# Weight requests moved ahead of conversions, the last head's sum on TensorE, and another order of the first four units of the output projection

## The edit

Four things are moved:

1. GpSimd requests Q and K weights of head h+2 together, before the five conversions of its round, instead of after two and four of them.
2. In the last head TensorE multiplies the exponentials with a matrix of ones into banks 2 and 7 (32 matmuls) in place of VectorE's accumulation, its split into two bfloat16 parts and the four matmuls over them. The value products of that head go to banks 5 and 6 instead of 3 and 4, and its scores use two banks instead of four.
3. The first four units of the output projection run in the order (tile 0, half 0), (tile 1, half 0), (tile 0, half 1), (tile 1, half 1).
4. The queue that loads the residual rows first waits for the four parts of the output weights' first half.

```diff
-    def sc_bank(m):
-        mm = m - 32 * (NH - 1)
-        return m % 2 if mm < 0 else (0, 1, 5, 6)[mm % 4]
+    def pv_bank(h):
+        return 3 if h < NH - 1 else 5
...
+    UNITS = [(0, 0), (1, 0), (0, 1), (1, 1)] + [(u // 2, u % 2) for u in range(4, 16)]
...
@@ pe_pv
-            if h > 0:
+            if h == NH - 1:
+                t.wait_ge(sem.act_ev, 6 * NH)
+                t.wait_ge(sem.dve_mq, NH)
+                t.wait_ge(sem.dve_sin, 6 * NH)
+                t.wait_ge(sem.act_rln, 2 * h)
+            elif h > 0:
                 t.wait_ge(sem.dve_ao, 2 * h)
         for qb in range(2):
-            ins = pe_mm(t, bank(3 + qb), A(vbuf[h // 2 % 2], kc * 256 + (h % 2) * 128, 128),
-                        A(ex[n % 4], qb * 512, 512), kc == 0, kc == NDC - 1)
+            e = A(ex[n % 4], qb * 512, 512)
+            if h == NH - 1:
+                ins = pe_mm(t, bank(2 if qb else 7), ones_sq.ap(), e, kc == 0, kc == NDC - 1)
+                if kc == NDC - 1:
+                    ins.then_inc(sem.pe_sum, 1)
+            ins = pe_mm(t, bank(pv_bank(h) + qb),
+                        A(vbuf[h // 2 % 2], kc * 256 + (h % 2) * 128, 128),
+                        e, kc == 0, kc == NDC - 1)
...
@@ pe_oproj
-        tt, half = u // 2, u % 2
+        tt, half = UNITS[u]
...
-            if u == 0 and dc == 8:
-                pe_sum(t, NH - 1)
...
@@ pe_prog
-        for tt in range(8):
+        for u in range(4):
+            pe_oproj(t, u)
+        pe_x1T(t, 0)
+        pe_oproj(t, 4)
+        pe_logits(t, 0)
+        pe_x1T(t, 1)
+        pe_oproj(t, 5)
+        pe_logits(t, 1)
+        for tt in range(3, 8):
             pe_oproj(t, 2 * tt)
-            if tt > 0:
-                pe_x1T(t, tt - 1)
+            pe_x1T(t, tt - 1)
             pe_oproj(t, 2 * tt + 1)
-            if tt > 0:
-                pe_logits(t, tt - 1)
+            pe_logits(t, tt - 1)
...
@@ dve_prog
-                if kc > 0:
+                if kc > 0 and h < NH - 1:
                     dve_acc(v, h, kc)
...
-            dve_hl(v, h)
+            if h < NH - 1:
+                dve_hl(v, h)
...
@@ pool_prog
-            for j in range(5 * h, min(5 * h + 2, 72)):
-                pool_convert(g, j)
-            if h + 3 < NH + 1:
-                g.wait_ge(sem.pe_proj, 6 * h + 2)
+            if h + 2 < NH:
+                g.wait_ge(sem.pe_proj, 6 * h + 6)
                 pool_q(g, h + 2)
-            for j in range(5 * h + 2, min(5 * h + 4, 72)):
-                pool_convert(g, j)
-            if h + 3 < NH + 1:
-                g.wait_ge(sem.pe_proj, 6 * h + 6)
                 pool_k(g, h + 2)
-            for j in range(5 * h + 4, min(5 * h + 5, 72)):
+            for j in range(5 * h, min(5 * h + 5, 72)):
                 pool_convert(g, j)
...
@@ sp_prog
         s.dma_start(bo_b.ap(), d_bo).then_inc(sem.bo, 16)
+        for q in range(4):
+            s.wait_ge(wos[q], 16)
         for tt in range(4):
```

More of the change, by code:

```diff
@@ L368, in pe_scores @@
                 t.wait_ge(sem.dve_rope, 6 * h + 3 + kc // 4)
[L369 to L373, removed]
+            if m >= 2:
                 t.wait_ge(sem.act_exp, m - 1)
@@ L376, in pe_scores @@
                 t.wait_ge(sem.act_v, 8)
-            pe_mm(t, bank(sc_bank(m)), A(kbuf[h % 2], kc * 128, 128),
+            pe_mm(t, bank(m % 2), A(kbuf[h % 2], kc * 128, 128),
                   A(qbuf[h % 2], qb * 512, 512), True, True).then_inc(sem.pe_sc, 1)
@@ L418, in pe_oproj @@
                     t.wait_ge(wos[4 * half + dc // 4], 16)
-                t.wait_ge(sem.act_ao, 2 * dc + 2)
+                if half == 0:
+                    t.wait_ge(sem.act_ao, 2 * dc + 2)
             for q2 in range(2):
@@ L644, in dve_ao, with dve_y @@
             v.wait_ge(sem.act_rin, 2 * h + qb + 1)
-            v.tensor_tensor(A(aoT, h * TL + qb * 512, 512), bank(3 + qb),
+            v.tensor_tensor(A(aoT, h * TL + qb * 512, 512), bank(pv_bank(h) + qb),
                             A(rinv, qb * 512, 512), ALU.mult).then_inc(sem.dve_ao, 1)
+    def dve_y(v, u):
+        tt, half = UNITS[u]
+        y = ybuf[tt % 4]
+        if half == 0:
+            v.wait_ge(sem.pool_bo, tt + 1)
+        if u == 0:
+            v.wait_ge(sem.dve_rope, 6 * NH)
+        v.wait_ge(sem.pe_o, u + 1)
+        for q2 in range(2):
+            yb = A(y, half * 1024 + q2 * 512, 512)
+            v.tensor_tensor(yb, bank((u % 2) * 2 + q2), yb,
+                            ALU.add).then_inc(sem.dve_y, 1)
+        for q2 in range(2):
+            i = 2 * half + q2
+            v.wait_ge(sem.dve_y, 2 * u + q2 + 1)
+            v.bn_stats(A(stt[tt % 2], 6 * i, 6),
+                       A(y, i * 512, 512)).then_inc(sem.dve_bn, 1)
     def dve_ln(v, tt):
         y, b6, m8 = ybuf[tt % 4], stt[tt % 2], mv[tt % 2]
[L651 to L666, removed]
+        v.wait_ge(sem.dve_bn, 2 * UNITS.index((tt, 1)) + 2)
         if tt >= 2:
@@ L920, in dve_prog @@
                     dve_fill(v, h, f)
-            dve_hl(v, h)
+            if h < NH - 1:
+                dve_hl(v, h)
         dve_ao(v, NH - 1)
-        for tt in range(8):
+        for u in range(3):
+            dve_y(v, u)
+        dve_ln(v, 0)
+        dve_y(v, 3)
+        dve_ln(v, 1)
+        dve_x1T(v, 0)
+        for tt in range(2, 8):
+            dve_y(v, 2 * tt)
+            dve_x1T(v, tt - 1)
+            dve_y(v, 2 * tt + 1)
             dve_ln(v, tt)
@@ L987, in act_exp @@
             s.wait_ge(sem.pe_pv, n - 3)
-            s.wait_ge(sem.dve_acc, acc_count(n - 4))
+            if n - 4 < 16 * (NH - 1):
+                s.wait_ge(sem.dve_acc, acc_count(n - 4))
         for qb in range(2):
             s.wait_ge(sem.pe_sc, 2 * n + qb + 1)
-            s.activation(A(ex[n % 4], qb * 512, 512), bank(sc_bank(2 * n + qb)), AF.Exp,
+            s.activation(A(ex[n % 4], qb * 512, 512), bank(qb), AF.Exp,
                          bias=mq_sb.ap()[:, h % 2:h % 2 + 1],
@@ L1008, in act_bv, with act_ln, act_x1T @@
             s.activation(o, o, AF.Identity, bias=A(bvc, h, 1)).then_inc(sem.act_ao, 1)
+    def act_ln(s, tt):
+        m8 = mv[tt % 2]
+        s.wait_ge(sem.dve_mv, tt + 1)
+        s.activation(A(m8, 2, 1), A(m8, 1, 1), AF.Ln,
+                     bias=eps_c.ap()).then_inc(sem.act_lnv, 1)
+        s.wait_ge(sem.act_lnv, tt + 1)
+        s.activation(A(m8, 3, 1), A(m8, 2, 1), AF.Exp,
+                     scale=-0.5).then_inc(sem.act_rstd, 1)
+        s.wait_ge(sem.dve_nmr, tt + 1)
+        s.activation(ybuf[tt % 4].ap(), ybuf[tt % 4].ap(), AF.Identity,
+                     bias=A(m8, 4, 1), scale=A(m8, 3, 1)).then_inc(sem.act_yn, 1)
+    def act_x1T(s, tt):
+        s.wait_ge(sem.pe_xT, 2 * tt + 1)
+        if tt > 0:
+            s.wait_ge(sem.pe_lg, tt)
+        s.copy(A(x1T, 0, 1024), tbank(6)).then_inc(sem.act_xT, 1)
     def act_prog(s):
@@ L1026, in act_prog @@
         act_bv(s, NH - 1)
[L1027 to L1041, removed]
+        act_ln(s, 0)
+        for tt in range(1, 8):
+            act_ln(s, tt)
+            act_x1T(s, tt - 1)
+        act_x1T(s, 7)
         s.wait_ge(sem.pe_lg, 8)
```

## What the kernel has to compute

```python
q, k, v = proj(Wq, bq), proj(Wk, bk), proj(Wv, bv)      # x: 4 x 2048 x 2048, 16 heads of 128
q, k = _apply_rotary(q, cos, sin), _apply_rotary(k, cos, sin)
attn = softmax(einsum('bhqd,bhkd->bhqk', q, k) * scale)
out = einsum('bsd,ed->bse', einsum('bhqk,bhkd->bhqd', attn, v), Wo) + bo
x = layernorm(x + out)
...
h1, h3 = einsum('th,efh->tef', x, W1), einsum('th,efh->tef', x, W3)
out = einsum('tef,ehf->th', silu(h1) * h3 * expert_w[:, :, None], W2)
x = layernorm(x + out)
```

## Baseline

| quantity | value |
|---|---|
| time, median of 3 runs (lowest to highest) | 1912.4 us (1867.8 to 1964.3) |
| the profiled execution's own time | 1870.1 us |
| its span, slowest of 8 cores | 1868.6 us |
| granted TensorE clock, mean, that core | 0.917 |
| PE / DVE / ACT / POOL busy share of the span | 82% / 43% / 33% / 20% |
| chain that ended last: DMA / PE | 52% / 37% |
| of it, conversions `we_bf<-we_t` | 32% |
| conversions: number, median us from issue to landing | 72, 22.3 |
| output weights `wo_sb<-wo_t`: number, median us to landing | 8, 59.0 |
| residual rows `ybuf<-x_rows`: number, median us to landing | 8, 12.9 |
| PE waiting for K weights `wk_sb<-wk_t` | 30.9 us in 5 waits |
| first seven requests of output weights issued from | 927.4 us |
| experts' first weights `w_a<-we_t` requested from | 998.6 us |
| last matmul of attention in the last head begins before | 979.5 us |
| PE's last unit of the output projection ends | 1133 us |

### One profiled run, no edit

The page is one execution under the profiler, slowest core; times in us unless marked ns, Lnnn a source line. Parts: engine busy times, 40 slices in busy tenths (PEclk is TensorE's granted clock), DMA queues, the critical chain, the costliest instruction groups (busy, mean ns, idle before and its releaser), DMA issues.

```text
span 1868.6 us, 25765 instructions; the slowest of 8 cores (1848.0 to 1868.6 us)
## 1 busy us (share of the span) xinstructions
PE 1524.8 (82%) x8449; PEld 797.0 (43%) x8449; DVE 804.8 (43%) x1175; ACT 618.2 (33%) x998; POOL 373.5 (20%) x375
## 2 busy tenths in 40 slices
PE   3689999999799898999865993409998799699970
PEld 2335555555455454555421441204443344344430
DVE  0167667776567665677773545101111011101104
ACT  0135555555455454555560221001111111011114
POOL 1100000000010000000122120313443244234420
PEclk9899999999899898999976996659999899899995
DMA  9999699999999999999999858792789988995349
GB/s 179 170 118 116 85 117 115 121 116 121 115 115 121 113 122 119 114 114 116 114 199 179 207 157 193 136 179 46 184 245 289 303 280 224 268 309 85 57 70 357
DMA packets 75775, 298.31 MB, mean 160 GB/s; under 512 B 20608, under 2 KB 20736, under 8 KB 65408
## 3 DMA queue, kind: packets, MB, share of 16 engines
q0 software_dynamic: 68592, 254.49, 83.1%
q1 hardware_dynamic: 7056, 42.18, 6.3%
HBM read 607.09 MB, written 121.63 MB: 390 GB/s over the span
## 4 chain that ended last, share of the span: by engine, by line
DMA 52%; PE 37%; issue 3%; DVE 3%; ACT 1%; POOL 1%; another core or an unknown queue 1%; ACTq 0%; SPq 0%; DVEq 0%; POOLq 0%
PE pb L272 35%; DMA we_bf<-we_t 32%; DMA y_rows<-ost,sidx 7%; DMA w_a<-we_bf,widx 4%; DMA xT<-x_t 3%; DMA w_a<-we_t 2%; DMA wk_sb<-wk_t 1%; DMA fy<-y_rows 1%; DVE acc L629 1%; DMA wg_sb<-wg_t 1%; DMA y_rows<-ybuf 1%; PE pb L473 1%; ACT ex L991 0%; PE pb L498 0%
## 5 line engine op out<-in xcount | busy, mean ns | idle before, releaser
L991 ACT ACTIVATE ex<-pb,mq_sb 128x512 bf16<-128x512 f32 x512 | 323.3, 684 | 302.7 <-PE pb L272 287.5
L629 DVE TENSOR_TENSOR acc<-acc,ex 128x1024 f32<-128x1024 f32 x224 | 284.3, 1269 | 146.5 <-ACT ex L991 143.3
L272 PE MATMUL pb<-xT,wk_sb 128*128 128x512 bf16 x1024 | 260.3, 386 | 32.7 <-DMA wk_sb<-wk_t 30.9
L272 PE MATMUL pb<-wv_sb,xT 128*128 128x256 bf16 x2048 | 250.0, 274 | 38.4 <-DMA bvc<-bv 26.4
L272 PEld LDWEIGHTS pb<-wv_sb,xT 128*128 128x128 bf16 x2048 | 199.0, 98 | 88.8 <-issue 41.2
L272 PE MATMUL pb<-w_a,xgT 128*128 128x512 bf16 x768 | 173.0, 384 | 69.2 <-DMA w_a<-we_bf,widx 69.2
L1087 POOL DMA_DIRECT2D we_bf<-we_t x72 | 49.4, 686 | 711.6 <-DMA we_bf<-we_t 701.1
L896 DVE COPY gT<-pb 128x1024 bf16<-128x1024 bf16 x23 | 15.9, 692 | 385.3 <-PE pb L498 385.3
L1077 ACT ACTIVATE ost<-pb,gate 128x512 f32<-128x512 f32 x92 | 62.5, 687 | 323.4 <-PE pb L272 219.8
L272 PEld LDWEIGHTS pb<-xT,wk_sb 128*128 128x128 bf16 x1024 | 100.9, 99 | 158.8 <-issue 43.3
L272 PE MATMUL pb<-ex,vbuf 128*128 128x512 bf16 x512 | 157.3, 391 | 12.6 <-DVE aoT L645 12.6
(11 more groups left out here) (159 smaller groups left out, 1510.8 us busy)
## 6 DMA issues: line engine op xcount, KB each, us to landing
we_bf<-we_t POOLq DMA_DIRECT2D x72, 1024.0 KB, 22.3
w_a<-we_t POOLq DMA_DIRECT2D x6, 2048.0 KB, 34.9
w_b<-we_t POOLq DMA_DIRECT2D x6, 2048.0 KB, 36.0
wv_sb<-wv_t POOLq DMA_DIRECT2D x8, 1024.0 KB, 26.8
xT<-x_t POOLq DMA_DIRECT2D x16, 512.0 KB, 12.1
wq_sb<-wq_t POOLq DMA_DIRECT2D x16, 512.0 KB, 22.5
wk_sb<-wk_t POOLq DMA_DIRECT2D x16, 512.0 KB, 25.8
wo_sb<-wo_t POOLq DMA_DIRECT2D x8, 1024.0 KB, 59.0
```

What stands on the lines that cost most here:

```text
L272: return t.matmul(o, lhsT, rhs, start=first, stop=last, skip_group_check=True)
L629: v.tensor_tensor(acc.ap(), acc.ap(), ex[n % 4].ap(), ALU.add).then_inc(sem.dve_acc, 1)
L991: s.activation(A(ex[n % 4], qb * 512, 512), bank(sc_bank(2 * n + qb)), AF.Exp, bias=mq_sb.ap()[:, h % 2:h % 2 + 1], scale=SCALE).then_inc( ...
```

## Timing with the edit

New time over old: 1.0169, so slower.

The change made the kernel slower. Five runs gave 1902.5 to 2007.7 us, median 1920.95 us, beside 1867.8 to 1964.3 us, median 1876.4 us, of the kernel before. In some executions of either kernel all cores of a die show a lower granted clock and take longer; the ratios of this document leave those out. The ratio here is 1.0169, 95% interval 1.0091 to 1.0247. The profiled execution took 1920.95 us, span 1919.0 us.

A forecast was written before the change was run, and what follows sets the result against it. Transfers were taken to bound the kernel until the output projection gets its weights; 0 for the requests, 14 us from hidden units and a 2 us hold cost given back made 14 us off 1868, about 1854; predicted 1855 us, range 1833 to 1893.

The forecast's parts named there:

- the gain passes on to the dispatch: Behind the first four output-projection units: TensorE's work until 1133 us, DMA has room, so the 14 us gain reaches the dispatch.
- Requests of Q and K weights moved ahead: In attention: removes part of 30.9 us of K-weight waits but no bytes; output weights land no earlier, so 0.
- The last head ends 10 to 15 us earlier through sums on TensorE: Last head: waits of 6.1 and 6.4 us and stretched accumulations go, 6 us of matmuls come; attention still ends ahead of weights.
- Two units hidden behind the landing of the weights, 14 us: Output projection start: four units done about when the second half of the weights lands, each about 7 us, hiding 14 us.
- the held residual rows, a cost of 2 us: At the output projection's first bank reuse: holding the rows costs perhaps 2 us, given back by weights landing a little sooner.
- Late loads of the experts would push the time to 1885 us: Residual rows push experts' first weight requests from 998 to about 1030 us; if backlog lasts past dispatch, time ends near 1885 us.

## Afterwards

### Why the prediction was wrong

The prediction was 1855 us, faster by 14 us, range 1833 to 1893 us. The kernel took 1921 us in the median; set against the kernel before it was 1.7% slower (ratio 1.0169, interval 1.0091 to 1.0247), and 1.8% when both were run again (1.0178, interval 1.0133 to 1.0223).

**The main cause of the outcome** is the order of two steps on ScalarE in the output projection. The change puts the norm of tile t+1 ahead of the copy of tile t's transposed half. ScalarE works through its program in order, the norm needs TensorE's next unit, and TensorE waits with the router's logits for the copy: six waits of 8.65 us and a short one, 52.3 us in all, where the kernel before waited 1.1 us for the copy. With the copy put ahead of the norm again and all else of the change kept, the kernel took 1848.9 us, 1.4% faster than before (ratio 0.9859, interval 0.9804 to 0.9914). With that order alone put into the kernel before, it took 1934.8 us, 3.2% slower (1.0315, interval 1.0239 to 1.0391).

**The step that failed** is "the gain passes on to the dispatch": behind the first four units the prediction took the projection as unchanged, TensorE's own work until its end, and had no term for TensorE waiting on ScalarE. It says nothing of ScalarE's order there; the account of the change says only that the operations are the same as before. The last twelve units took 53 us more than before: on core 0 they ran from about 1036 to 1131 us before (three units done at 1028.6 us and about 7 us for the fourth) and from 1005 to 1153 us after. Five of the waits lie in that stretch, 43 us; the other 10 us are about what the five units behind the waits took longer than 7.07 us each (8.3 to 9.9 us). The trace of the kernel before could have told: a copy followed the norm of its own tile, and behind it ScalarE sat idle for 9.3 us until the next tile's statistics. Whatever is moved behind that idle time starts that much later.

**Requests of Q and K weights moved ahead, counted as 0**: right within the noise. With the requests alone moved, the kernel took 1874.0 us (ratio 1.0003, interval 0.9968 to 1.0039); on core 0 TensorE's waits for K weights, 35.4 us, went, attention ended 43 us earlier, and the waits for output weights rose from 13.7 to 53.6 us. The DMA engines were 1.01 busy from 300 to 900 us and 1.04 from there to 1010 us, and the last projection matmul began at 1129.0 us, beside 1130.9 us before. With the copy in its old place and the rest of the change, the ratio was 0.9859 with the requests ahead and 0.9873 without, and these intervals overlap widely.

**The last head ends 10 to 15 us earlier through sums on TensorE**: not borne out. With only the requests moved, and the sums still on VectorE, attention ended at 937.7 us on core 0; with the whole change it ended at 939.5 us, and at 942.5 us with the copy in its old place. With the requests where they were before, the copy in its old place and the rest of the change kept, it took 47.3 us on core 0 from the first request of output weights, which waits for the last projection of Q, K and V, to the last attention matmul, where the kernel before took 51.2 us: some 4 us, not 10 to 15. The accumulations stretched to 5.3 us had stood beside bias additions on GpSimd; with only the requests moved these came after attention, and no accumulation took more than 1.23 us. The Trainium skill, GPSIMD Engine Reference, section "Specifications", says that GpSimd's SBUF interfaces are shared with VectorE, which contends when its instruction has two SBUF inputs; the accumulation has two, and 5.3 us beside a bias addition and 1.23 us without one agree. In the change TensorE then waited 23.4 us for output weights on core 0 in any case, so an attention that ends some us earlier or later moved little; the sums on TensorE were not tried alone.

**Two units hidden behind the landing of the weights, 14 us, and the held residual rows, a cost of 2 us**: the sum was too small, and the second term had the wrong sign. With the copy in its old place the change gained 26 us (0.0141 x 1869). Of it, most hangs on the hold: without it the ratio was 0.9976 (interval 0.9955 to 0.9997), with it 0.9859 (0.9804 to 0.9914), or 0.9873 (0.9816 to 0.9930) with the Q and K requests back. Run side by side, the last of these took 1866.8 us and the kernel without the hold 1879.9 us. The prediction saw the wait that the hold makes, measured as 6.0 us, and not what the hold keeps out of the way of the output weights: the four residual rows of 1024 KB each, and the experts' first weights, requested 33 us later with it. The fourth unit was done 21 us earlier with the hold (1017.9 against 1039.0 us). The new order of units and the sums, together with the requests and without the hold, leave 4 to 5 us (0.0024 x 1885), where the prediction had 14 us for the order of units alone. Which of the parts the hold needs beside it was not tried.

**Late loads of the experts would push the time to 1885 us**, the strongest way to the other side that was named: the requests did go out later (1004.9 us instead of 997.6 us on core 0, 1024.5 us instead of 998.6 us on core 7), but they cost nothing that can be seen; with the same late requests and the copy in its old place the kernel was faster than before.

**The clock adds to the wait.** In the output projection from 1060 to 1100 us the granted clock on core 0 was 0.96 before and 0.88 after. Around one of the waits core 0 reads, first the instructions, then the clock (the third number from the end) in the stretches of its two units:

```profile
1057.22 0.57 PE L274 MATMUL pb<-wg_sb,x1T 128*128 128x8 bf16 x16 [8.64 <-ACT x1T L1054]
1057.65 9.60 PE L274 MATMUL pb<-wo_sb,aoT 128*128 128x512 bf16 x32
...
1067.98 7.07 PE L274 MATMUL pb<-wo_sb,aoT 128*128 128x512 bf16 x32
```

```profile
1057.65:1067.25 9.60, 9.60 (x41) 3.94 (x38) 0.00 (x0) 0.00 (x0) 3.08 (x1) 0.73 1.04 243
1067.98:1075.05 7.07, 7.07 (x35) 3.04 (x32) 2.44 (x5) 0.00 (x0) 1.92 (x1) 1.00 0.87 290
```

TensorE is idle for 8.64 us, the next unit takes 9.60 us at 0.73, between the levels of 1.2 and 2.4 GHz, and the one behind it 7.07 us at 1.00, the level of 2.4 GHz. So a wait of 8.64 us cost about 11 us. On core 7 the same 40 us read 1.00 before and 0.72 after, but there a unit with no wait ahead of it also took 8.57 us at 0.81, so that figure is not the waits' alone. The Trainium skill, TensorE: Matmul & The Clock Gate, section "Part 1: The HAM clock gate (the "warmup" mystery)", says that the default state of this clock is the throttled one and that activity releases it. The trace agrees: the slow unit is the one right behind the idle time.

### What to carry to other kernels

When a loop is split into helpers and put together again, compare, for each engine, the position of every step before and after, and ask of each step that moved behind another what the other waits for; an idle engine does not help a step that stands second in its program. Where transfers set the end of a stage, work saved on the engines turns into waits, and what moves the end is which bytes go first: here a wait of 6 us that held back transfers not yet needed made the kernel about 1% faster (ratio 0.9976 without it, 0.9859 and 0.9873 in two variants with it). Waits of equal length, 8.65 us each time, came here from an order of steps: they went when that order alone was undone.

### What the runs showed of the hardware

In the first profile of the change cores 6 and 7 had a granted clock of 0.84 from 160 to 300 us, with TensorE busy for all 140 us, while the other six cores, cores 4 and 5 of the same die among them, had 1.00 with TensorE busy for 136 to 137 us. On core 7 it stood at 0.81 in every 20 us from 120 to 260 us, and was 1.00 again from 280 us on. Attention ended 22 us later there (961.6 us on core 7, 939.5 us on core 0). A second profile of the same kernel had nothing of it: 1.00 on all eight cores in that stretch, and a mean of 0.915 to 0.919. So a low clock can take two cores of a die and leave the other two, and the slowest core of one profile may say more of that than of the kernel.
